# Discarded matmuls in four spans of TensorE, the first k transfers on ScalarE's queue, and a new order of the contexts behind the indices

### What does this kernel compute?

```python
x = x + tanh(g_xattn) * xattn(layernorm(x), ctx_1024)   # q from x, k and v from ctx, causal softmax, Wo
xt = layernorm(x).reshape(-1, 256)
gout = xt @ Wg.T
topv, topi = top_k(gout, 2);  w = softmax(topv)
comb = einsum('tke,tk->te', one_hot(topi, 8), w)
g = einsum('th,efh->etf', xt, W1) + b1;  v = einsum('th,efh->etf', xt, W2) + b2
eo = einsum('etf,ehf->eth', silu(g) * v, W3) + b3
x = x + tanh(g_ffn) * einsum('eth,te->th', eo, comb)
```

### Which lines change?

TensorE gets four groups of matmuls whose result nobody reads (20, 15, 8 and 17 of them, 512 columns each): ahead of the first transposes, behind the first v product, behind the last mixes, and behind the first token table. The first group multiplies a tile that VectorE clears at the start. Of the first sequence's stack the three transfers of k are issued by ScalarE, no longer by SyncE behind those of q. In the last attention step ScalarE copies the transposed `x2` ahead of the high half of a context. On VectorE `bo_rows` is scaled two copies earlier, and behind the indices the two low halves of the last weights, the denominators, the contexts and the first block's outputs stand in another order.

```diff
             stack(0, q_stack[0], 0, 0)
-            stack(1, k_stack[0], 0, 0)
...
             qk_high(1, 0)
+            for slot, part in ((0, HI), (1, HI), (2, LO)):
+                act.wait_ge(k_st if part == LO else k_hi, 1)
+                act.dma_start(k_stack[0][HD * slot:HD * (slot + 1), :, :].rearrange("p (a m) t -> p a (m t)", m=HG),
+                              qk_st[1][part][:, :, :].rearrange("p m t -> p (m t)")).then_inc(stack_in[0], 16)
             x_high(1)
...
+                if final(b):
+                    x2_turn_out(b - 2)
                 if has(b - 1):
                     ctx_high(b - 1, 0)
-                if has(b - 2):
+                if has(b - 2) and not final(b):
                     x2_turn_out(b - 2)
...
+            def keep_clock(n, left, right):
+
+                for _ in range(n):
+                    pe.matmul(score[:, 2, :, :].rearrange("p h t -> p (h t)"), left, right, start=True, stop=True)
+
+            wide = aw[HI][:, 0, :, :].rearrange("p k d -> p (k d)")
+            nothing = x2T[:, HI, :, :].rearrange("p k t -> p (k t)")
+            pe.wait_ge(blank[0], 1)
+            keep_clock(WARM[0], nothing[:, 0:P], nothing)
             pe.wait_ge(setup_v, SETUP_PE)
...
             pe.wait_ge(aw_lo, 4)
+            keep_clock(WARM[1], ident[:, :], wide)
...
             mix(B - 1, 1, (B - 1) % 2)
+            keep_clock(WARM[2], ident[:, :], wide)
             token_table(0)
+            keep_clock(WARM[3], ident[:, :], wide)
             pe.wait_ge(idx_done, 4)
...
             dve.sem_inc(y_done, CREDIT)
+            dve.memset(x2T[:, HI, :, :].rearrange("p k t -> p (k t)"), 0.0).then_inc(blank[0], 1)
             dve.wait_ge(x0_in, 16)
...
+            dve.tensor_scalar(bo[:, :], bo[:, :], tg[:, 0:1], None, ALU.mult).then_inc(setup_v, 1)
             dve.tensor_copy(io16[:, :, :], cst[:, C_IO:C_IO + P].unsqueeze(2).to_broadcast([P, P, CHUNK]))
             dve.tensor_copy(tok16[:, :], cst[:, C_TOK:C_BLK])
-            dve.tensor_scalar(bo[:, :], bo[:, :], tg[:, 0:1], None, ALU.mult).then_inc(setup_v, 1)
...
-            for buf in range(1, WC):
+            def last_low(buf):
+
                 c = ((B - 1) * WC + buf) * WE
...
             denominators(B - 2, 1)
             context(B - 2, 1)
             context_low(B - 2, 0)
+            last_low(1)
+            context_low(B - 2, 1)
+            last_low(2)
             denominators(B - 1, 0)
-            context_low(B - 2, 1)
             context(B - 1, 0)
-            denominators(B - 1, 1)
-            context(B - 1, 1)
             dve.wait_ge(idx_done, 4)
             loaded = load_experts(0)
             dve.wait_ge(bias_in, 48)
             dve.wait_ge(wlo_done, WC * B)
             first_out(0, 0, 0, e[0])
             h_out(0)
+            denominators(B - 1, 1)
+            context(B - 1, 1)
             residual(B - 2)
...
+WARM = (20, 15, 8, 17)
```

More of the change, by code:

```diff
@@ L251, in flamingo_kernel @@
             ).split())
-        attnw_in, stack_in, y_in, w_in, xg_in, shift_in, route_v, gates_stored = ([sem(f"{name}_{i}") for i in range(n)] for name, n in (
-            ("attnw_in", 2), ("stack_in", 2), ("y_in", 2), ("w_in", WC), ("xg_in", 4), ("shift_in", HG),
+        attnw_in, blank, stack_in, y_in, w_in, xg_in, shift_in, route_v, gates_stored = ([sem(f"{name}_{i}") for i in range(n)] for name, n in (
+            ("attnw_in", 2), ("blank", 1), ("stack_in", 2), ("y_in", 2), ("w_in", WC), ("xg_in", 4), ("shift_in", HG),
             ("route_v", 2), ("gates_stored", 2)))
```

### Where does the old version spend its time?

The page is one execution under the profiler, slowest core; times in us unless marked ns, Lnnn a source line. Parts: engine busy times, 40 slices in busy tenths (PEclk is TensorE's granted clock), DMA queues, the critical chain, the costliest instruction groups (busy, mean ns, idle before and its releaser), DMA issues. The chain is left out here.

```text
span 384.3 us, 8838 instructions
## 1 busy us (share of the span) xinstructions
PE 311.7 (81%) x2870; PEld 219.6 (57%) x2892; DVE 278.2 (72%) x606; ACT 204.1 (53%) x334; POOL 206.4 (54%) x162
## 2 busy tenths in 40 slices
PE   1566879796877987637999999999999999999710
PEld 0455657574665665434566566666666666666510
DVE  3674699798989797898976889766666666666610
ACT  3357669777877686503455565344444444444310
POOL 6045658594958394313465456555555565555331
PEclk9959899999999899886999999999999999999985
DMA  7955455847384647891233333333333223233210
GB/s 242 290 196 105 147 142 206 190 151 218 125 205 137 193 131 188 288 341 49 59 109 55 58 50 57 67 46 63 52 55 58 45 44 57 47 55 49 29 14 0
DMA packets 29253, 44.35 MB, mean 115 GB/s; under 512 B 6592, under 2 KB 23104, under 8 KB 28832
## 3 DMA queue, kind: packets, MB, share of 16 engines
q1 hardware_dynamic: 21728, 34.38, 29.9%
q0 software_dynamic: 7488, 9.48, 15.4%
HBM read 29.06 MB, written 9.37 MB: 100 GB/s over the span
## 5 line engine op out<-in xcount | busy, mean ns | idle before, releaser
L783 PE MATMUL ps<-ffn_w_hi,xn 128*128 x312 | 100.8, 385 | 0.3 <-ACT xn L592 0.3
L738 POOL DMA_INDIRECT out<-y_out,scatter_rows x24 | 38.8, 1615 | 39.5 <-issue 17.3
L783 PE MATMUL ps<-ffn_w_lo,xn 128*128 x156 | 59.9, 384 | 0.0
L783 PE MATMUL ps<-ffn_w_hi,region_w 128*128 x312 | 57.5, 273 | 2.0 <-DVE region_w L1539 1.5
L728 POOL DMA_INDIRECT region_x<-token_rows,gather_rows x39 | 40.3, 1035 | 32.9 <-DVE region_w L1526 10.6
L657 POOL TENSOR_TENSOR ffn_w_lo<-region_w,ffn_w_hi 128x1024 f32 (+1 forms) x22 | 47.5, 2163 | 8.2 <-ACT region_w L455 8.1
L1526 DVE SCALAR_TENSOR_TENSOR region_w<-ps,region_a 128x512 f32<-128x512 f32 x78 | 50.2, 686 | 0.3 <-issue 0.3
L783 PEld LDWEIGHTS ps<-ffn_w_hi,xn 128*128 128x128 f16 x312 | 30.9, 99 | 34.1 <-issue 2.5
L586 ACT ACTIVATE region_w<-ps 128x512 f16<-128x512 f32 x39 | 23.3, 596 | 48.2 <-PE ps L1026 48.0
L783 PE MATMUL ps<-ffn_w_lo,region_w 128*128 x156 | 42.5, 273 | 0.0
L738 POOL DMA_INDIRECT out<-xn,scatter_rows x15 | 23.9, 1592 | 29.4 <-issue 15.9
(11 more groups left out here) (172 smaller groups left out, 718.2 us busy)
## 6 DMA issues: line engine op xcount, KB each, us to landing
region_w<-in_wffn SPq DMA_DIRECT2D x24, 512.0 KB, 4.2
region_a<-region_q SPq DMA_DIRECT2D x48, 128.0 KB, 3.4
region_a<-in_bffn SPq DMA_DIRECT2D x2, 1920.0 KB, 7.7
region_a<-in_y SPq DMA_DIRECT2D x8, 256.0 KB, 3.6
out<-region_x SPq DMA_DIRECT2D x8, 256.0 KB, 5.0
token_rows<-x2h SPq DMA_DIRECT2D x8, 256.0 KB
region_x<-in_x SPq DMA_DIRECT2D x1, 1792.0 KB, 11.0
region_a<-in_bffn SPq DMA_DIRECT2D x1, 1280.0 KB, 6.9
```

The lines of the kernel that those rows point to most:

```text
L738: pool.indirect_dma_start(out_flat[0:known, :], bass.IndirectOffsetOnAxis(ap=idx_s[:, i:i + 1], axis=0), yo[place(i)], None, bounds_check= ...
L783: mm = pe.matmul(dst, left(a, k), right(c, k), start=(n == 0), stop=(n == 3 * kts - 1))
```

### How long did it take before?

| what | before |
|---|---|
| time, median of 3 runs | 386.63 us (384.47 to 388.46) |
| the profiled execution: time, span | 386.24 us, 384.3 us |
| TensorE matmuls busy | 311.7 us (81%) |
| VectorE busy | 278.2 us (72%) |
| ScalarE busy | 204.1 us (53%) |
| GpSimd busy | 206.4 us (54%) |
| granted clock of TensorE, mean | 0.943 |

### What did the forecast say?

TensorE is gapless through the expert stage, so the end moves with that stage's start, behind a chain of waits mostly on VectorE. Terms: 0.9 + 0.3 + 1.0 = 2.2 us, from 386.6 to 384.4 us, range 381.0 to 386.8.

### Did it help?

The kernel now needs 0.54% more time.

The changed kernel took 389.48 us (median of 20 runs, 386.29 to 392.92), the kernel before 387.19 us (20 runs beside them): a ratio of 1.0054, 95% interval 1.0032 to 1.0077. It is slower by half a per cent. Times are medians of all runs of a kernel, while a ratio leaves out the runs over 1.5% above its kernel's fastest, so the two can differ a little. The profiled execution took 392.38 us, near the upper end of its runs, so its stages tell where time goes and not how much it is in the median; a second profile of the same kernel stands among the experiments.

The account below looks back on a forecast made before the run.

Parts of the forecast that it names:

- VectorE's wait for the second scores: Front, VectorE: the 2.00 us wait about halves; with the projections behind it 0.5 to 1.5 us net, 0.9 summed.
- The front: Up to the first row maxima: kept clock and earlier k transfers end first scores about 2 us sooner; 0.9 us summed.
- The 2 us: Front, TensorE: the first scores end about 2 us sooner through the kept clock and earlier k transfers.
- VectorE's run behind this load: Front: VectorE reaches the first maxima only at 23.32 us, from a run starting when x's large load lands at 17.48.
- VectorE at the start of the expert stage: Expert stage up to the third product: only VectorE's idle time can go, 0.5 to 1.8 us, 1.0 in the sum.
- The first products: Expert stage, TensorE: at full clock they take 2.6 us less, most of it turning into a wait for VectorE.
- The strongest way to the other side: k's transfers delay x's load by 1 us or more, VectorE's late context and low halves delay the first block: 387.5 us.
- The term for the earlier copy of x2: Routing, last attention step: the earlier copy of x2 gives another 0.3 us.

### Why was the prediction wrong?

A gain of 2.2 us was forecast (384.4 us, from 381.0 to 386.8); the kernel became slower by 0.54%, 389.48 us. The main cause is two parts of the change whose costs outweigh the gain of the rest: the new order on VectorE behind the indices, and the second group of discarded matmuls, which stands behind a wait in which TensorE's clock falls. With the order put back and the group moved ahead of the wait the kernel took 384.39 us, a ratio to before of 0.9884 (0.9835 to 0.9932). With only the order put back the ratio was 0.9987, with only the group moved 0.9982, against 1.0054 for the whole change. That 384.39 us is also the forecast time is chance: the new order is not in that kernel, and VectorE's wait for the second scores, from whose shortening the forecast drew, is 2.00 us in it as before.

The front, which is the time up to the first row maxima: the forecast had the kept clock and the earlier k transfers end the first scores about 2 us sooner, and put a gain of 0.9 us into the sum for the second scores' shorter wait and the projections behind them. This step failed. The second group was meant for the idle time behind the first v product, but the program puts it behind the wait for the last attention weight's low half, which VectorE makes only after the load of x has landed. In the changed kernel TensorE had idled 4.38 us by then, the 15 matmuls took 6.24 us, most of them at the lower clock (4.97 us in a second profile), and the first row maxima started at 26.86 us (25.66), against 23.32 before. VectorE's wait for the second scores fell from 2.00 to 0.88 us, as forecast, but they came so late that the second maxima started at 30.16 us (28.96), against 27.75. With this group left out the first maxima started at 23.89 and the kernel took 387.33 us (0.9984); with it ahead of the wait 385.90 us (0.9982). The 2 us were not there without the group either: with it left out the first scores started at 20.71 us, against 20.92 before, because they now waited for a mask that VectorE casts behind the load of x (which landed at 18.25 us there, 17.48 before). That VectorE's run behind this load sets the first maxima was right: in four of the five traces without the group behind the wait they started 5.6 to 5.8 us behind the landing.

What makes the group cost looks like an interaction. Alone in the kernel before, it followed an idle time of 2.82 us, took 3.41 us, and the kernel fell to 384.58 us (0.9937). The first group shortens the first projections as it should (the last of them ends at 15.0 us in place of 16.6), but the load of x does not come sooner, so that gain turns into more idle time ahead of the second group. Over the five traces with the group behind the wait it took 3.41 us after 1.78, 2.82 and 3.15 us of idle time, 4.97 us after 4.34 and 6.24 us after 4.38. The Trainium skill (TensorE: Matmul & The Clock Gate, section "Wait — 56ns, not 53.3ns?") gives 426.7 ns from start to start for a 512-column matmul at 1.2 GHz and 215.7 ns at 2.4 GHz. The traces come near that, with 6.24 / 15 = 0.416 us each where most of the group ran at the lower clock and 3.41 / 15 = 0.227 where the granted clock was 1.00. The times do not show the interaction: with the first group left out the second took 3.41 us, yet the kernel took 388.80 us (1.0011, 0.9972 to 1.0051), and this interval overlaps the changed kernel's. So that the group costs in its place is shown, and why is read from the traces.

VectorE at the start of the expert stage: the forecast had only VectorE's idle time to win there, 0.5 to 1.8 us, 1.0 in the sum. This failed in its sign. It counted the operations up to the residual that the third product waits for, which are the same, and not where they stand against the wait. The new order moves the last denominators and context, 2.2 us, from the time in which VectorE waits for the first products to behind the first block's outputs. VectorE's idle time rose from 1.20 to 3.59 us, the stretch from the outputs to the residual from 8.91 to 10.78, and TensorE's wait for the residual from 0.51 to 1.55. The order alone, in the kernel before, made that stretch 10.79 us and the kernel slower by 0.46% (388.71 us, interval 0.13 to 0.80%). In that kernel GpSimd's second gather also took 2.00 us in place of 0.97, TensorE waited 1.03 us for its rows, and the first products started 25.11 us behind the last step's first `shift_rows` copy, 24.68 before.

The first products: the forecast had them 2.6 us shorter at the full clock, most of it turning into a wait for VectorE. Of the seven traces with the third and fourth groups only two kept the clock, a granted 1.00 over these products; in the other five it was 0.54 to 0.72 (0.58 before). In the two they took 2.99 us, 5.12 before, which is 2.1 us less. This did not turn into a wait: the third product followed the last step's first `shift_rows` copy by 39.32 and 39.43 us, against 41.10 and 41.07 in two traces with the same order in which the clock fell, and TensorE waited about as long for the residual in all four, 1.55 to 1.58 us. What became shorter was VectorE's idle time ahead of the outputs, 2.21 and 2.32 us against 3.97 and 3.96.

The strongest way to the other side was put at 387.5 us. It named VectorE's late context, which is right, at a time that was too little, and a load of x held up by k's transfers, which the runs do not bear out: VectorE began on x at 17.5 to 18.0 us in three traces without them and at 16.8 to 19.4 in seven with them, to both sides. No run put back these transfers alone.

The term for the earlier copy of x2, 0.3 us, holds in most traces: from the last step's first `shift_rows` copy to the indices it is 17.84 to 17.86 us in five of the seven with it, and 18.23 or 18.24 in the three without. In the other two, the changed kernel's first profile among them, it is 18.32 and 18.33.

Open: how often the second group is slow in the changed kernel (both of its profiles show it); what decides whether the clock is kept, as idle time alone does not order the traces: ahead of the first products TensorE idled 1.42 and 0.78 us with the old order put back, and the granted clock over them was 0.64, while it idled 1.37 and 1.45 us in the changed kernel's second profile and the clock was 1.00; which of the other parts gives the gain of 1.2% that is left with both costs undone; and the last stretch, from the first third product to the end, which took from 191.0 to 195.1 us over the ten traces without following any part of the change.

### What carries over to other kernels?

Where an engine takes its instructions in order, look at which wait a filler stands behind. In this kernel 15 discarded matmuls ahead of the wait cost nothing against leaving them out (0.9982 and 0.9984); behind it they started after 4.38 us of idle time, ran mostly at the lower clock, and held up the scores that followed. A part that helps alone can hurt in company: the same matmuls in the same place gave 0.6% alone and cost 0.7% in the changed kernel, where the idle time ahead of them was longer. And before operations are moved on a busy engine, mark which of them run while it would wait anyway; moving those behind the wait is a cost though their sum is unchanged.

### What did the runs show of the hardware?

With the new order GpSimd's second gather instruction took 2.00 us in place of 0.97 while VectorE made a low half of the weights (1.22 us, from two inputs in SBUF) beside it; it took 1.83 to 2.01 us in the six traces with that order and 0.97 or 0.98 in the four without. The Trainium skill (SBUF — State Buffer, section "SBUF: two separate sides") says that VectorE and GpSimd share a pair of ports by an exclusive lock: of a VectorE operation with two SBUF inputs and a GpSimd operation that reads SBUF, the one that starts first holds the pair for its whole length and the other is blocked. The trace agrees with such a hold, by 1.03 us, but no run here isolates it.
